# Flamingo block on 8 cores: a new order of the first products of TensorE and of VectorE's taps

## What was changed

TensorE: `spread_taps` and `dt_bias(0)` move ahead of `x_proj(0)`, with the wait for b2; `dt_bias(0)` stood behind it. The products without a use shrink from 10 to 3 and from 3 to 2. `in_proj1(1)` moves from behind `spread_C0(1)` to right behind `in_proj1(0)`, ahead of the product with D*u. VectorE: `make_taps(1)` goes ahead of `split_bc(0)`, and the statistics of the layer norm go behind it.

```diff
-WARM_FIRST = [4, 10, 3]
+WARM_FIRST = [4, 3, 2]
...
             in_proj0()
+            spread_taps()
+            pe.wait_ge(sm("ld_b2"), 16)
+            dt_bias(0)
             warm_up(WARM_FIRST[1])
-            spread_taps()
             pe.wait_ge(sm("ld_b1"), 16)
             x_proj(0)
-            pe.wait_ge(sm("ld_b2"), 16)
-            dt_bias(0)
             warm_up(WARM_FIRST[2])
             pe.wait_ge(sm("ld_dt"), 16)
             dt_proj(0)
...
             pe.wait_ge(sm("ctx1_halved"), 1)
             pe.wait_ge(sm("taps1_ready"), 2)
-            in_proj1(0)
+            for h in range(NH):
+                in_proj1(h)
             pe.wait_ge(sm("Du_ready"), 1)
...
             spread_C0(1)
-            in_proj1(1)
...
             make_taps(0)
+            make_taps(1)
+            split_bc(0)
             v.wait_ge(sm("ld_b1"), 16)
             norm_stats(xs, NT)
-            split_bc(0)
-            make_taps(1)
             v.wait_ge(sm("rstd_ready"), 1)
```

## What the kernel has to compute

```python
def xattn(hidden, z, in_proj_w, conv_w, conv_b, x_proj_w, dt_proj_w, dt_proj_b, A_log, D):
    x = einsum('ed,bld->bel', in_proj_w, hidden)          # input projection, 128 -> 256 channels
    u = silu(causal_conv(x, conv_w) + conv_b)             # 4 taps a channel
    x_dbl = einsum('ke,bel->bkl', x_proj_w, u)            # x projection: 8 dt rows, 16 B, 16 C
    dt_lo, Bm, Cm = split(x_dbl, [8, 24], axis=1)
    delta = softplus(einsum('er,brl->bel', dt_proj_w, dt_lo) + dt_proj_b)
    A = -exp(A_log)
    # for each of the 16 states n: scan over time
    #   s = s * exp(delta * A[n]) + delta * u * Bm[n];   y += s * Cm[n]
    y = (y + D * u) * silu(z)
    return swapaxes(y, 1, 2)

x = x + tanh(g_xattn[0]) * xattn(ctx, layernorm(x), layer 0)
x = x + tanh(g_ffn[0])   * experts(layernorm(x))
x = x + tanh(g_xattn[1]) * xattn(ctx, layernorm(x), layer 1)
x = x + tanh(g_ffn[1])   * ternary_ffn(layernorm(x))
```

## Baseline

| what | us |
|---|---|
| time, median of 3 runs | 220.45 |
| span of the profiled execution, slowest core (core 5) | 219.6 |
| spans of the 8 cores | 216.2 to 219.6 |
| TensorE busy | 202.1 (92%) |
| VectorE / ScalarE / GpSimd busy | 149.9 / 98.2 / 102.0 |
| first expert product of TensorE | 64.74 |
| first scan of layer 0 / third / last (start) | 21.77 / 27.34 / 53.71 |
| one scan and one product after it, start to start, when nothing is waited for | 1.72 |
| ScalarE: dt's absolute value starts; first exponential of the scan starts | 16.07; 20.88 |
| VectorE: split of B and C (four operations, from the first's start to the last's end) | 14.30 to 15.79 |
| TensorE's one long idle stretch ahead of the scan | 20.30 to 22.31 |
| granted clock of TensorE, 16.9 to 22.3 / 22.3 to 28.3 / 28.3 to 36 / 36 to 56 | 1.00 / 0.62 / 0.63 / 1.00 |

### Profiler output for the unedited kernel

How to read it: one execution, slowest core, us unless ns; L and a number is a source line. 1 busy time by engine, 2 the same in 40 slices (tenths; PEclk the granted TensorE clock), 3 DMA queues, 4 the chain that set the end, 5 groups by cost and what they waited for, 6 DMA issues and landing times.

```text
span 219.6 us, 2841 instructions; the slowest of 8 cores (216.2 to 219.6 us)
## 1 busy us (share of the span) xinstructions
PE 202.1 (92%) x1015; PEld 166.4 (76%) x1015; DVE 149.9 (68%) x243; ACT 98.2 (45%) x200; POOL 102.0 (46%) x83
## 2 busy tenths in 40 slices
PE   5996889776799999999999999999999999998894
PEld 4864467553688888888888888888888888876682
DVE  0667699598659487576848749549549548787883
ACT  3529696798321734235453153152245332525231
POOL 1010666399010495564654654655655658050300
PEclk9999659999999999999999999999999999999999
DMA  5999960000000038544444456444440000000000
GB/s 136 236 307 340 349 247 3 0 0 0 3 0 0 0 130 319 177 143 143 146 143 145 143 221 260 143 145 143 143 146 0 0 0 3 0 0 0 0 3 25
DMA packets 4928, 23.84 MB, mean 109 GB/s; under 512 B 809, under 2 KB 937, under 8 KB 4530
## 3 DMA queue, kind: packets, MB, share of 16 engines
q1 hardware_dynamic: 4914, 23.66, 32.0%
HBM read 23.53 MB, written 0.13 MB: 108 GB/s over the span
## 4 chain that ended last, share of the span: by engine, by line
PE 76%; ACT 9%; DVE 6%; POOL 3%; issue 2%; DMA 2%; POOLq 1%; DVEq 0%; ACTq 0%
PE banks L764 38%; PE banks L779 19%; PE banks L682 4%; ACT banks L424 2%; PE banks L604 2%; DMA pa<-in_pa 2%; PE banks L634 1%; PE banks L626 1%; ACT BCs L405 1%; PE banks L646 1%; PE banks L612 1%; POOL dBu L288 1%; PE banks L619 1%; PE banks L671 1%; PE banks L640 1%
## 5 line engine op out<-in xcount | busy, mean ns | idle before, releaser
L764 PE MATMUL banks<-zt,raw 128*128 128x256 f32 x384 | 87.1, 380 | 0.0
L764 PEld LDWEIGHTS banks<-zt,raw 128*128 128x128 f32 x384 | 72.1, 190 | 9.3
L327 POOL TENSOR_TENSOR work<-work 128x512 f32<-128x512 f32 x22 | 37.7, 1711 | 53.8 <-DVE work L1080 53.8
L288 POOL TENSOR_TENSOR dBu<-du,BCs 128x512 f32<-128x512 f32 x31 | 43.3, 1406 | 16.8 <-ACT BCs L405 16.7
L779 PE MATMUL banks<-raw,work 128*128 128x256 f32 x192 | 45.0, 379 | 0.0
L1079 DVE SCALAR_TENSOR_TENSOR work<-work,banks 128x512 f32<-128x512 f32 x24 | 16.5, 686 | 38.2 <-ACT work L532 38.2
L532 ACT ACTIVATE work<-banks 128x512 f32<-128x512 f32 x24 | 14.3, 597 | 62.9 <-PE banks L764 62.9
L779 PEld LDWEIGHTS banks<-raw,work 128*128 128x128 f32 x192 | 36.4, 190 | 5.0
L977 DVE TENSOR_TENSOR_SCAN hs<-dA,dBu 128x512 f32<-128x512 f32 x16 | 21.5, 1345 | 2.6 <-POOL dBu L288 2.6
L977 DVE TENSOR_TENSOR_SCAN hs<-banks,dBu 128x512 f32<-128x512 f32 x16 | 19.5, 1218 | 4.5 <-ACT banks L424 2.6
L682 PE MATMUL banks<-prod,pb 128*128 128x256 f32 x64 | 18.2, 416 | 2.7 <-DVE prod L989 2.7
(11 more groups left out here) (209 smaller groups left out, 206.6 us busy)
## 6 DMA issues: line engine op xcount, KB each, us to landing
raw<-in_experts SPq DMA_DIRECT2D x24, 768.0 KB, 5.0
stage<-in_wffn SPq DMA_DIRECT2D x3, 1024.0 KB, 9.1
pb<-in_pb SPq DMA_DIRECT2D x1, 489.5 KB, 5.8
pb<-in_pb SPq DMA_DIRECT2D x1, 360.0 KB, 4.2
pa<-in_pa SPq DMA_DIRECT2D x1, 306.5 KB, 3.6
hadw<-in_pb SPq DMA_DIRECT2D x1, 256.0 KB, 6.6
out<-u SPq DMA_DIRECT2D x1, 128.0 KB, 1.7
onehot<-in_identb SPq DMA_DIRECT2D x3, 2.0 KB, 3.2
```

Source lines behind the costliest of these rows:

```text
L288: pool.tensor_tensor(dBu[:, n % NB], du[ly], Bs[:, m % 2, k % 2:k % 2 + 1, :].broadcast_to([P, NH, L]), ALU.mult).then_inc(sm("bmul_done"), 1)
L327: pool.tensor_tensor(av, av, combB[:, c % 2:c % 2 + 1, :].broadcast_to([P, SB, L]), ALU.mult).then_inc(sm("wmul_done"), 1)
L764: ins = pe.matmul(PS[:, 2 * g + s % 2, b * L:(b + 1) * L], w4[:, k, g, b * P:(b + 1) * P], xT[:, k, :], start=(k == 0), stop=(k == KD - 1))
```

## On the chip

Run time went up by 1.1%.

The changed kernel is slower: 222.92 us median of 21 runs beside 221.37 for the kernel before run beside it, ratio 1.0108 with a 95% interval of 1.0088 to 1.0129. The forecast was 217.3 us, faster by 3.

The account below looks back on a forecast made before the run. TensorE was taken to bound the kernel from slice 12 on, before that a chain through all engines, holding the whole change; 1.6 + 1.6 = 3.2 us, passed on whole to the experts, gave 217.3 us (215.3 to 219.8, 8 in 10).

Parts of the forecast that it names:

- The step that failed: TensorE, start of layer 0: x projection at 11.2 us instead of 12.34, 1.1 us earlier, with the bias ahead of it.
- VectorE gives part back: VectorE, layer 0: statistics (0.74 us) behind the split, make_delta near 16.9 instead of 17.36, first scan gains about 0.7, not 2.
- Layer 1's projection in one piece removes ScalarE's wait: Layer 1's projection complete near 20 us: ScalarE's wait of 2.0 goes, third scan near 25.7 instead of 27.3.
- ScalarE's wait of 2.4 us for layer 1's dt projection: TensorE has 3.7 us less work at clock 0.62, dt projection comes earlier, most of the wait goes: 1.6 us counted.
- The rival named as the strongest: TensorE idle from 8 to 24 us, clock at half, 3 us lost, 2 gains unused: 221.8 us; slower by over 0.5%: 0.09.

## Review

### Why the prediction was wrong

The main cause: with the early order and fewer fillers TensorE ran its first products at half rate (the taps' product on six of eight cores, the bias of dt on seven), and since the bias now stood ahead of the x projection, all of them delayed it. Averaged over the cores the x projection started at 12.99 us instead of 11.09, the first scan at 23.24 instead of 20.52. With only TensorE's early order and fillers put back, and the rest of the change kept, the kernel took 219.63 us, ratio 0.9966, against 1.0108 with them.

- **The step that failed: the x projection was to come 1.1 us earlier.** It was priced with full-rate times: taps 1.98, then a wait for the second load until 9.7 us, bias 0.9, three fillers 0.6. On the slowest core TensorE first sat idle for 1.41 us until the taps' row had landed, and then took 3.70, 1.87 and 1.28 us from start to start. That is 6.9 us instead of 3.5. The second load (issued at 3.67, 4.9 us to land) was there by 8.6, before the bias could start at 11.08. At the full rate of the kernel before, the same products from the same mean start of 6.66 us would have put the x projection near 10.2 us (an estimate: 1.91 for the taps, 0.87 for the bias and 0.76 for three fillers, each from start to start in that kernel, and no wait for the second load). So half rate cost about 2.8 us there, and turned a gain of 0.9 into a loss of 1.9. The times had been read from rows behind ten fillers, and with ten put back ahead of the taps all eight cores ran the taps in 1.98 us again. A filler in the changed kernel takes 421 ns there, and 275 ns in the kernel before. The Trainium skill, TensorE: Matmul & The Clock Gate, Part 1 ("What's actually happening"), says that "the default state is throttled, and activity releases the throttle". The trace agrees: 421 ns with an idle TensorE shortly before, 275 behind ten fillers more.
- **VectorE gives part back.** The layer norm's statistics, moved behind the split of B and C, were to take back part of the gain. Right in kind: the way from x projection to first scan took 10.25 us on average instead of 9.43, and 10.00 with TensorE's early order and fillers put back. (The prediction's own starts for dt's delta, 16.9 instead of 17.36, are a gain of 0.46, and it carried 0.7 on to the first scan.) But hardly any of it reached the third scan once TensorE was late: with VectorE's order alone put back the kernel took 223.5 us, ratio 1.0142, because ScalarE then waited 2.71 us for TensorE's second spread of B.
- **Layer 1's projection in one piece removes ScalarE's wait.** Right, and worth more than forecast. The forecast let it bring the third scan 0.9 us closer to the first (1.6 us less the 0.7 of the first scan), though it had read a wait of 2.0. Averaged over the cores the third scan of the changed kernel follows the first after 4.56 us instead of 5.94. Made alone this part gives 219.12 us, ratio 0.9930.
- **ScalarE's wait of 2.4 us for layer 1's dt projection was to shrink by 1.6.** It shrank by 0.8, and from third to last scan the mean went only from 25.78 to 25.52 us. The wait was put down to TensorE's backlog at half clock. That was part of it: on the slowest cores the way from third scan to this product went from 11.00 to 9.69 us. But with the backlog gone the product still started at 38.54, since TensorE has a spread of B ahead of it, which waited 0.82 us for a copy of ScalarE. The rest of the wait is TensorE's order, and averaged over the cores that way went only from 10.41 to 10.15 us.
- **The rival named as the strongest came true in its first half, and earlier than told.** It had TensorE idle between 8 and 24 us, the clock at half before the x projection and through the scan's first states, and the kernel at 221.8 us (its terms, 3 us lost and 2 of the gains unused, add up to 222.3). On the slowest core the rate was low from the taps on, at 7.4 us, but from 22 to 42 us, in the scan's first states, the granted clock read 1.00. A chance of 0.09 was too small for a change that takes fillers away from an engine whose granted clock fell to 0.62 in the kernel before, behind one idle stretch of 2.0 us.
- **Not foreseen: the last sums** of layer 0's scan on TensorE. On four of eight cores they took about 3.6 us instead of 1.99, so that there the experts started 12.5 us behind the last scan, instead of 10.9 (in the kernel before the first expert product starts at 64.58 us, and not at 64.74 as the table of its times has it). That is 1.6 us that only those cores pay, the slowest one among them. The slowest core without them spans 220.7 us instead of 221.4. The granted clock of that core in the stretches 36 to 42, 42 to 46, 46 to 54 and 54 to 60 us (the number before the last two):

```profile
36.00:42.00 6.00, 4.04 (x19) 2.38 (x17) 5.02 (x7) 4.29 (x11) 2.50 (x2) 1.00 0.01 3
42.00:46.00 4.00, 3.56 (x12) 2.71 (x13) 3.88 (x5) 4.00 (x10) 3.54 (x3) 0.57 0.00 0
46.00:54.00 8.00, 6.35 (x31) 4.52 (x29) 6.73 (x9) 7.32 (x16) 7.84 (x8) 1.00 0.00 0
54.00:60.00 6.00, 4.09 (x12) 2.59 (x10) 2.88 (x6) 2.81 (x4) 1.04 (x1) 0.72 0.00 0
```

Slow last sums came on no core of the kernel before, on one of eight with layer 1's projection moved alone, on none with the fillers cut alone or with TensorE's early order and fillers put back, on seven with VectorE's order put back, on four with three fillers moved ahead of the taps, and on one with ten. So they are frequent where the early order meets few fillers, and are part of what these cost. On each of these 17 cores the granted clock had also been low somewhere between 36 and 46 us, which only two of the other 47 cores show; why the clock falls so long after the part that was changed is open.

How much of the 1.4% is rate and how much is the bias's place is not fully split. Ten fillers ahead of the taps, in the changed order, gave full-rate taps on every core and still 1.0076. The cut of the fillers alone, in the old order and without the rest of the change, gave 1.0089. So on the time of the slowest core each of the two costs about 1% by itself, and the two don't add. On the mean core it is the pair that costs: the cut alone took it from 217.4 to 216.8 us, the early order with ten fillers from 216.7 (TensorE's order put back) to 217.8, and both together to 219.8.

### What to carry to other kernels

A product's duration holds only together with what TensorE did before it: where a change takes fillers away or opens a gap, price the products behind it at both rates, from rows at both. Time a change of fillers on the slowest core: the cut alone left the mean core at 216.8 us (217.4 before) and moved the slowest from 218.8 to 221.3. When one engine's gap is closed, ask which engine ends the next wait; here 0.84 us won on VectorE at the first scan was gone by the third, behind TensorE's program order.

### What the runs showed of the hardware

- The granted clock of the profile's windows didn't show the half rate at the start. It reads 1.00 from 6.5 to 14 us on the changed kernel's slowest core, while taps took 3.78 us instead of 1.98 and fillers 421 ns instead of 275. Durations of like products tell the rate there. That stretch of core 4, with the granted clock as the number before the last two:

```profile
6.50:14.00 7.50, 6.62 (x13) 3.72 (x14) 4.25 (x9) 1.98 (x6) 0.00 (x0) 1.00 0.96 281
```

  The Trainium skill, TensorE: Matmul & The Clock Gate, Part 1 ("Seeing it yourself"), warns that recorded clock events can be unreliable. This trace agrees: a granted clock of 1.00 beside taps of 3.78 us.
- The same program on eight cores of one run splits in two: with three fillers ahead of the taps they took 1.98 us on five cores, 2.14 on one and 3.78 on two, with starts between 6.75 and 7.56. The two slow ones started at 7.55 and 7.56, and the one before them, at 7.54, took 1.98. Their input projections had begun at 4.25, 4.26 and 4.23 us. What decided between them, these hundredths of a microsecond or something else, is not shown.
- Idle time between input projection and taps doesn't settle the rate by itself. In the changed kernel core 5 idled for 0.39 us and ran the taps at 3.77 us, but cores 0 and 1, which started them at 6.83 and 7.00 us after longer gaps, took 1.98 and 2.08. Three fillers in that place turned two fast cores of eight into six; what sets the others apart is open.
